# Twelve-head attention by tiles of six heads x 21 query rows instead of by single heads

### What does this kernel compute?

```python
h = _layernorm(x, ln1_g, ln1_b)
qkv = (h @ qkv_w.T).reshape(b, n, 3, HEADS, hd).transpose(2, 0, 3, 1, 4)
q, k, v = (qkv[0], qkv[1], qkv[2])
attn = jax.nn.softmax(jnp.einsum('bhnd,bhmd->bhnm', q, k) * scale, axis=-1)
a = jnp.einsum('bhnm,bhmd->bhnd', attn, v)
a = a.transpose(0, 2, 1, 3).reshape(b, n, d)
a = a @ proj_w.T + proj_b
x = x + a
```

### What does the change do?

Two heads' groups of six (HC = 6) are taken in tiles of 21 query rows, so that a score tile has 126 rows, one row per head and query, by 288 keys: 14 tiles per batch and group, 112 in all. GpSimd lays out the tile's queries six times, each masked to one head. The weights stay undivided; each head's values get a column of ones beside their 16 columns, so that row 16 of the output is the sum. The tile of weights is transposed in three blocks of 126 rows x 96 keys; ScalarE and VectorE take turns in copying it out. The outputs of four heads are transposed back, divided by their sums on VectorE, and laid in `y96`; the projection then goes by two groups of 96 rows, and its bias is added to `z` by GpSimd ahead of the attention. The loops of the attention are written out instead of looped on the chip. The diff, with the removed functions left out (they are shown above):

```diff
--- before.py
+++ after.py
@@ -72,6 +72,11 @@
...
+HC = H // CK
+RB = 21
+BT = (N + RB - 1) // RB
+NK = B * HG
+NU = B * CK * BT
...
@@ -82,7 +87,7 @@
...
+LD_FUSED = 16 * (1 + 3 + 4 + 4 + 2 + 6 + 4 + 3)
...
@@ -149,12 +154,10 @@
...
-        P4 = [big[0:CP, NT * N * j:NT * N * (j + 1)].rearrange("p (i n) -> p i n", i=NT) for j in range(8)]
...
+        PT = [big[0:CP, NT * HC * N * i:NT * HC * N * (i + 1)].rearrange("p (c h n) -> p c h n", c=NT, h=HC)
+              for i in range(3)]
+        P_rows = [yT[0:HC * RB, N * i:N * (i + 1)] for i in range(4)]
+        o_sum = [yT[:, N * (4 + i):N * (5 + i)] for i in range(2)]
...
@@ -174,7 +177,9 @@
...
+        wproj = sb("wproj", [128, HG, C])
+        wproj96 = sb("wproj96", [CP, CK, C])
+        o_rec = sb("o_rec", [CP, NT, 4])
...
@@ -182,6 +187,7 @@
...
+        qb = [q.rearrange("p k m -> p (k m)")[0:CP, :] for q in qg]
...
@@ -225,9 +231,6 @@
...
-        sumh = sb("sumh", [CP, 4, NT])
...
@@ -286,16 +289,18 @@
...
@@ -326,6 +331,22 @@
...
+        def tile_of(u):
+            bo, t = divmod(u, BT)
+            return bo // CK, bo % CK, t, min(RB, N - RB * t)
+        def output_step(u):
+            b, x = divmod(u - (BT + 3), CK * BT)
+            if b >= 0 and x < NT + 2 and x != NT:
+                return HG * b, min(x, NT)
+            b, x = divmod(u - (CK * BT + 3), CK * BT)
+            if b >= 0 and x < 2 * NT + 4:
+                G, x = divmod(x, NT + 2)
+                if x != NT:
+                    return HG * b + 1 + G, min(x, NT)
+            return 0, None
...
@@ -596,7 +617,7 @@
...
-                project(b, oT, wproj[0], R_P0)
+                project(b, oT, wproj, R_P0)
                 free_banks()
...
@@ -604,70 +625,76 @@
             qkv96(7, wqkv96[1])
             free_banks()
...
+            def row_scores(u):
+                b, o, t, n = tile_of(u)
+                pe.wait_ge(mh_q, u + 1)
+                if u >= 3:
+                    pe.wait_ge(mh_exp, u - 2)
+                pe.matmul(bank[u % 3][0:HC * n, 0:N], qb[u % 4][:, 0:HC * n], kT[0:CP, o, N * b:N * b + N],
+                          start=True, stop=True).then_inc(mh_s, 1)
+            def turn_rows(u):
+                b, o, t, n = tile_of(u)
+                pe.wait_ge(mh_exp, u + 1)
+                if u >= 3:
+                    pe.wait_ge(mh_odd if u % 2 == 0 else mh_even, (u - 3) // 2 + 1)
                 for c in range(NT):
...
+                    mm = pe.transpose(bank[3 + u % 3][0:CP, HC * n * c:HC * n * (c + 1)],
+                                      P_rows[u % 4][0:HC * n, CP * c:CP * c + CP], ident[0:HC * n, 0:HC * n])
+                mm.then_inc(mh_t, 1)
+            def outputs(k, c):
+                b, G = divmod(k, HG)
+                last = BT * (CK * b + (4 * G + 3) // HC + 1) - 1
+                if c == 0:
+                    pe.wait_ge(mh_v, 1)
+                    pe.wait_ge(mh_even, (last + 2) // 2)
+                    pe.wait_ge(mh_odd, (last + 1) // 2)
+                    if k:
+                        pe.wait_ge(mh_oc, k)
+                for j in range(4):
+                    o, r = divmod(4 * G + j, HC)
+                    mm = pe.matmul(bank[6][HP * j:HP * j + HP, 0:N], vpad[0:CP, NT * b + c, 4 * G + j, :],
+                                   PT[(CK * b + o) % 3][:, c, r, :], start=(c == 0), stop=(c == NT - 1))
+                if c == NT - 1:
+                    mm.then_inc(mh_o, 1)
+            def turn_outputs(k):
+                if k:
+                    pe.wait_ge(mh_oT, k)
+                pe.wait_ge(mh_oc, k + 1)
                 for i in range(NT):
...
+                    mm = pe.transpose(bank[7][0:CP, 128 * i:128 * i + 128], o_sum[k % 2][:, CP * i:CP * i + CP],
+                                      ident[:, :])
+                mm.then_inc(mh_e, 1)
+            for u in range(NU + 13):
+                if u < NU:
+                    row_scores(u)
+                if 2 <= u < NU + 2:
+                    turn_rows(u - 2)
+                k, part = output_step(u)
+                if part is not None:
+                    if part < NT:
+                        outputs(k, part)
+                    else:
+                        turn_outputs(k)
+            pe.wait_ge(mh_oT, NK)
+            for b in range(B):
+                turn96_of("o", b)
+            for b in range(B):
+                pe.wait_ge(act_evac, free_at[("yT", "o", b, CK - 1)])
                 for i in range(NT):
...
+                    ps = claim(("proj", R_P1, b, i), "dve")
+                    t = NT * b + i
+                    for k in range(CK):
+                        mm = pe.matmul(ps[0:CP, 0:C], yT96[:, k, CP * t:CP * t + CP], wproj96[:, k, :],
+                                       start=(k == 0), stop=(k == CK - 1))
+                    done(mm, "dve")
...
@@ -938,29 +965,37 @@
...
             queries(7, HD ** -0.5)
...
+            def keep_rows(u):
+                b, o, t, n = tile_of(u)
+                i = CK * b + o
+                act.wait_ge(mh_t, u + 1)
+                if i >= 3:
+                    act.wait_ge(mh_o, HG * ((i - 3) // CK) + 2 + (i - 3) % CK)
+                act.activation(PT[i % 3][:, :, :, RB * t:RB * t + n],
+                               bank[3 + u % 3][0:CP, 0:NT * HC * n].rearrange("p (c h n) -> p c h n", c=NT, h=HC),
+                               ACT.Copy).then_inc(mh_even, 1)
+            def keep_outputs(k):
+                act.wait_ge(mh_o, k + 1)
+                if k >= 2:
+                    act.wait_ge(mh_e, k - 1)
+                act.activation(o_sum[k % 2], bank[6][:, 0:N], ACT.Copy).then_inc(mh_oc, 1)
+            for u in range(NU + 13):
+                if 3 <= u < NU + 3 and (u - 3) % 2 == 0:
+                    keep_rows(u - 3)
+                if u < NU:
+                    b, o, t, n = tile_of(u)
+                    act.wait_ge(mh_max, u + 1)
+                    if u >= 4:
+                        act.wait_ge(mh_t, u - 3)
+                    act.activation(P_rows[u % 4][0:HC * n, :], bank[u % 3][0:HC * n, 0:N], ACT.Exp,
+                                   bias=nm[u % 4][0:HC * n, :]).then_inc(mh_exp, 1)
+                k, part = output_step(u)
+                if part == NT - 1:
+                    keep_outputs(k)
+            evac96("o")
...
@@ -1218,40 +1253,41 @@
             for b in range(B):
...
             keys_values(7, head_values)
...
+            def keep_rows(u):
+                b, o, t, n = tile_of(u)
+                i = CK * b + o
+                dve.wait_ge(mh_t, u + 1)
+                if i >= 3:
+                    dve.wait_ge(mh_o, HG * ((i - 3) // CK) + 2 + (i - 3) % CK)
+                dve.tensor_copy(PT[i % 3][:, :, :, RB * t:RB * t + n],
+                                bank[3 + u % 3][0:CP, 0:NT * HC * n].rearrange("p (c h n) -> p c h n", c=NT, h=HC))\
+                    .then_inc(mh_odd, 1)
+            def divide_outputs(k):
+                b, G = divmod(k, HG)
+                dve.wait_ge(mh_e, k + 1)
+                turned = bank[7][0:CP, 0:NT * 128].rearrange("p (i j d) -> p i j d", i=NT, j=4)
+                link(dve.reciprocal(o_rec[:, :, :], turned[:, :, :, HD]))
+                dve.tensor_tensor(y96[:, NT * b:NT * b + NT, 64 * G:64 * G + 64]
+                                  .rearrange("p t (j d) -> p t j d", j=4), turned[:, :, :, 0:HD],
+                                  o_rec[:, :, :].unsqueeze(3).to_broadcast([CP, NT, 4, HD]), ALU.mult)\
+                    .then_inc(mh_oT, 1)
+            for u in range(NU + 13):
+                if 3 <= u < NU + 3 and (u - 3) % 2:
+                    keep_rows(u - 3)
+                if u < NU:
+                    b, o, t, n = tile_of(u)
+                    dve.wait_ge(mh_s, u + 1)
+                    if u >= 4:
+                        dve.wait_ge(mh_exp, u - 3)
+                    dve.tensor_reduce(nm[u % 4][0:HC * n, :], bank[u % 3][0:HC * n, 0:N], AX.X, ALU.max,
+                                      negate=True).then_inc(mh_max, 1)
+                k, part = output_step(u)
+                if part == NT:
+                    divide_outputs(k)
+            dve.wait_ge(bias_added, 1)
             for b in range(B):
                 add_projection(z, b, R_P1)
...
@@ -1599,31 +1635,26 @@
...
+            pool.wait_ge(act_evac, free_at[("u", B - 1, HG - 1)])
+            pool.memset(vpad[0:CP, :, :, HD:HD + 1], 1.0).then_inc(mh_v, 1)
+            pool.wait_ge(ln_y, B * 7 + B)
+            pool.tensor_tensor(z[:, :, :], z[:, :, :],
+                               row[0:CP, R_P1:R_P1 + C].unsqueeze(1).to_broadcast([CP, TT, C]), ALU.add)\
+                .then_inc(bias_added, 1)
+            for u in range(NU):
+                b, o, t, n = tile_of(u)
+                if t == 0:
+                    pool.wait_ge(act_evac, free_at[("qk", 7, b, 0, o)])
+                if u >= 4:
+                    pool.wait_ge(mh_s, u - 3)
+                r0 = N * b + RB * t
```

(57 more changed lines are left out.)

### What does the profiler show before the change?

How to read it: one execution, slowest core, us unless ns; L and a number is a source line. 1 busy time by engine, 2 the same in 40 slices (tenths; PEclk the granted TensorE clock), 3 DMA queues, 4 the chain that set the end, 5 groups by cost and what they waited for, 6 DMA issues and landing times.

```text
span 1137.6 us, 19876 instructions
## 1 busy us (share of the span) xinstructions
PE 947.5 (83%) x6304; PEld 741.7 (65%) x6305; DVE 576.8 (51%) x1845; ACT 457.3 (40%) x1376; POOL 246.8 (22%) x369
## 2 busy tenths in 40 slices
PE   5788888699999898997877777893799963993996
PEld 2358758578677585865655555563799952783995
DVE  0395584735344353544577777336533456355334
ACT  0163644126445252541377777300345521230552
POOL 1100000313122231310222222010444411011441
PEclk9899989899999899998999999755899975995998
DMA  9600000200000000000000000009211146023112
GB/s 369 186 1 1 1 1 1 84 1 1 1 1 1 1 0 1 0 1 1 0 1 1 0 1 1 1 3 257 88 45 44 42 104 140 1 73 140 39 45 77
DMA packets 26615, 49.88 MB, mean 44 GB/s; under 512 B 4336, under 2 KB 20256, under 8 KB 25408
## 3 DMA queue, kind: packets, MB, share of 16 engines
q1 hardware_dynamic: 22400, 40.69, 12.1%
q0 software_dynamic: 4160, 8.46, 2.3%
HBM read 41.28 MB, written 7.86 MB: 43 GB/s over the span
## 4 chain that ended last, share of the span: by engine, by line
PE 72%; DVE 18%; issue 4%; DMA 3%; ACT 1%; POOL 1%; SPq 0%; DVEq 0%; ACTq 0%; POOLq 0%
PE bank L550 10%; PE bank L754 7%; PE bank L558 6%; PE bank L717 5%; PE bank L509 4%; PE bank L615 4%; PE bank L526 3%; DVE big L1231 3%; PE bank L727 3%; PE bank L366 3%; PE bank L628 3%; PE bank L516 2%; PE bank L595 2%; PE bank L646 2%; DVE st L1024 2%
## 5 line engine op out<-in xcount | busy, mean ns | idle before, releaser
L550 PE MATMUL bank<-low,qg 96*120 96x288 f32 x464 | 130.3, 407 | 2.7 <-DVE h L1155 2.2
L1550 POOL TENSOR_TENSOR rstd<-ve,mhalf 96x3 f32<-96x3 f32 (+1 forms) x44 | 35.6, 808 | 378.4 <-DVE ve L1030 378.4
L911 ACT ACTIVATE pt<-bank,nm 120x288 f32<-120x288 f32 x116 | 58.0, 500 | 114.8 <-DVE nm L1184 114.8
L1580 POOL TENSOR_TENSOR qg<-low,wlT 96x240 f32<-96x240 f32 x116 | 68.6, 595 | 163.4 <-PE bank L550 138.3
L1184 DVE TENSOR_REDUCE nm<-bank 120x1 f32<-120x288 f32 x116 | 53.1, 458 | 83.9 <-PE bank L550 82.9
L558 PEld LDWEIGHTS bank<-wms,pt 121*96 121x96 f32 x696 | 84.1, 163 | 14.8
L952 ACT ACTIVATE big<-bank,nmh 96x288 f32<-96x288 f32 x144 | 71.0, 495 | 54.3 <-DVE nmh L1240 54.3
L550 PEld LDWEIGHTS bank<-low,qg 96*120 96x120 f32 x464 | 76.9, 184 | 19.3 <-DVE h L1155 3.1
L558 PE MATMUL bank<-wms,pt 121*96 121x120 f32 x696 | 88.8, 266 | 0.0
L754 PE MATMUL bank<-low,big 128*128 x504 | 87.6, 330 | 0.7 <-ACT big L975 0.7
L754 PEld LDWEIGHTS bank<-low,big 128*128 128x128 f32 x504 | 81.6, 190 | 3.8 <-issue 3.7
(11 more groups left out here) (233 smaller groups left out, 1756.5 us busy)
## 6 DMA issues: line engine op xcount, KB each, us to landing
low<-in_ew SPq DMA_DIRECT2D x16, 579.0 KB, 7.4
big<-in_patches SPq DMA_DIRECT2D x8, 1024.0 KB, 14.3
big<-in_ew SPq DMA_DIRECT2D x4, 1152.0 KB, 14.0
big<-in_ew SPq DMA_DIRECT2D x4, 768.0 KB, 20.5
tokens<-y SPq DMA_DIRECT2D x3, 864.0 KB, 19.9
z<-results SPq DMA_DIRECT2D x8, 216.0 KB, 3.9
low<-in_qkv_w SPq DMA_DIRECT2D x2, 768.0 KB, 20.7
big<-in_ew SPq DMA_DIRECT2D x4, 384.0 KB, 12.6
```

What stands on the lines that cost most here:

```text
L550: mm = pe.matmul(bank[u][0:MR, 0:N], qg[u][0:r, k, :], kT[0:r, k, N * b:N * b + N], start=(k == 0), stop=(k == CK - 1))
L911: act.activation(pt[u][0:MR, :], bank[u][0:MR, 0:N], ACT.Exp, bias=nm[u][0:MR, :], accum_out=sums[u][0:MR, :]).then_inc(tk_exp, 1)
L1580: pool.tensor_tensor(qg[u][0:CP, :, :].rearrange("p k (h n) -> p k h n", h=H), qT[0:CP, :, bass.ds(n0, RT)].unsqueeze(2).to_broadcast([CP, ...
```

### How fast was the old version?

| | before |
|---|---|
| device time, median of 3 runs | 1143.56 us (1139.86 to 1145.01) |
| the profiled execution's own time | 1139.38 us |
| its span | 1137.6 us |
| TensorE matmuls busy | 947.5 us, 83% |
| VectorE busy | 576.8 us, 51% |
| ScalarE busy | 457.3 us, 40% |
| GpSimd busy | 246.8 us, 22% |
| mean granted TensorE clock | 0.900 |

### What did the forecast say?

TensorE was taken to set the attention's pace, 124 us against 174, a gain of 50; the projection gains 15. So 1143.6 - 65 gives 1079, said as 1082 us for unseen waits, range 1066 to 1104.

### What happened to the run time?

The edit saved 6.2% of the run time.

| | before | after |
|---|---|---|
| device time, median of 4 runs | 1141.71 us | 1070.15 us (1067.95 to 1071.8) |
| ratio to before, 95% interval | | 0.938 (0.9355 to 0.9406) |
| span of the profiled execution | 1137.6 us | 1067.4 us |
| first score pass of the attention, on the span | 555.04 us | 552.77 us |
| attention, to the end of the last output | 173.9 us | 127.0 us |

What follows compares the result with a forecast made beforehand.

Steps and rivals of the forecast that it cites:

- Attention: 124 us forecast: Attention: TensorE's 115 to 128 us, with filling and some stalls, put at 124 us against 174, a gain of 50.
- VectorE was put at 86 us: Attention: 112 maxima of 0.45 us, 56 copies of about 0.45 us and 12 small divisions, some 86 us.
- ScalarE was put at 87 us: Attention: 112 exponentials of 0.50 us, 56 copies and 12 more, about 87 us.
- GpSimd's masking was put at 0.4 us a tile: Attention: masking 126 columns per tile, 45 us in all, off the path.
- TensorE was to be busy for 115 to 128 us: Attention: tiles 104 us, 12 output rounds 20, turning outputs back about 4, less what passes save back to back.
- A tile was counted with 0.93 us: Attention, TensorE: two score passes of 0.27 us and three transposes of 0.13 us per tile; 112 tiles take 104 us.
- fewer, fuller tiles cut the work of VectorE and ScalarE most: Attention: named source of the lighter load, leaving VectorE some 86 us and ScalarE about 87 us, so TensorE sets the pace.
- each engine wait for the others in turn: Old attention, 174 us: TensorE busy for 136, VectorE 123, ScalarE 119, each waiting for the others in turn.
- Projection: a gain of 15 us forecast: Projection behind the attention, 37 us before: four passes per tile instead of eight, 18 us, plus about 4 for transposing divided outputs.
- waits it could not see: Whole kernel: allowance that raised the forecast from 1079 to 1082 us.
- 18 us even at half clock: Projection: the four remaining passes for each of 12 tiles take 18 us, even with TensorE at half clock.
- The other side: Attention: one tile in flight, some 2.1 us each, makes it 235 us and the kernel about 1190; slower given 0.03.

### Why was the prediction right, and where it was not?

The forecast was 1082 us, in a range from 1066 to 1104 us; measured were 1070.15 us, against 1141.7 us before. Main cause of the 72 us: the division of the attention weights left VectorE and the way from exponential to transpose. In the kernel before, TensorE stood still for 38 us of the 174 us of the attention, and 36.6 us of that ended with VectorE's division. The old kernel with nothing but the division left out (its outputs stay undivided) took 131.6 us for the attention and, in one execution, 1085.6 us in all, against 1142.7: 57 us of gain without a single new tile, 42 in the attention and 16 in the projection behind it, where the clock did not fall. The changed kernel still divides, but on the outputs: 12 reciprocals of 229 ns and 12 multiplications of 353 ns, 7 us in all, where the divisions and reciprocals of the weights kept VectorE busy for 56.8 and 7.8 us.

**Attention: 124 us forecast, 127 us measured.** The sizes held in sum. VectorE was put at 86 us for the maxima, the copies and the divisions, and these groups took 50.4, 29.1 and 7 us (a copy took 0.52 us where 0.45 was put, the divisions 7 where the sum leaves some 10; as a union, with overlaps counted once, VectorE was busy for 79 us); ScalarE was put at 87 us, and took 55.6, 27.0 and 4.9 us; GpSimd's masking was put at 0.4 us a tile and took 0.393. TensorE was to be busy for 115 to 128 us, and was for 124 of the 127 us. A tile was counted with 0.93 us and took 0.81. The count divided the durations of groups in the old trace, which hold the end of their last pass, though the next group already runs by then: nine transposes last 0.95 us there, but what follows them starts 0.78 us after they do. A tail of 7 us, in which the last eight heads' outputs are made, turned and divided in series, with 2.7 us of waits, took part of that back.

**What the forecast named as the source was not the main one.** It said that fewer, fuller tiles cut the work of VectorE and ScalarE most, and took the division's disappearance along without a price. It also had each engine wait for the others in turn, where 36.6 of TensorE's 38 us ended with one instruction, the division. That the time of the attention came out right although its cause was read wrong is in part luck: with TensorE's passes as the limit, the sum does not ask which waits vanish. Set back to tiles of 96 rows, with all the rest as changed, the kernel took 1087.9 us: the fuller tiles are worth 15 us of attention (141.9 against 127.0). With the fuller tiles and the new order, but the weights divided and their sums read by ScalarE as before, the attention took 154.1 us and the kernel 1094.3. The gains do not add up, as they take away the same waits: the division's removal is worth 42 us of attention alone in the old arrangement and some 24 us in the new one (24.1 by the kernels' times; 27.1 by the attention of the profiled execution, of which 2.6 are a fall of the clock). The new arrangement also has a price that fuller tiles have to pay first: at equal tiles of 96 rows and without division of the weights, it took 141.9 us, and the old one 131.6. Of these 10 us the turning of the outputs is 5.9 us of TensorE's busy time, and the output passes, taken in three parts of eight, show 24.1 us instead of 20.0; the rest was not taken apart.

**Projection: a gain of 15 us forecast, 23.6 us measured.** This is the term that was mis-sized, and its 8.6 us are the largest part of the 12 us by which the forecast was too high. The rest is 3 us that it added for waits it could not see, a base that was 1143.6 us then and 1141.7 us now, and a start of the attention 2.3 us earlier, which is within the spread of the runs, less 3 us that the attention took more; this adds up to within 1 us. The forecast counted "18 us even at half clock" for the passes; they took 8.0 us, because the clock did not fall. The forecast took the half clock of the old projection for a given, where it was a consequence: in the last round of the old attention TensorE was busy for 0.14 and 0.18 us of two microseconds, and some 2 us later the granted clock went from 1.00 to 0.50 and stayed there through 36.6 us of unbroken work. The old kernel with those pauses filled by matmuls that compute nothing of use kept the clock at 1.00 and gained 17.5 us (1125.2 against 1142.7), 16.4 of them between the attention and the gate. So with the old projection the clock is worth some 16 us, and the four passes instead of eight for each tile, with the bias gone from TensorE, are worth 7 more. In the other order it is the reverse: in the changed kernel with the weights divided again the clock fell ahead of the new projection, and the way to the gate took 21.7 us, against 41.0 before and 17.5 with the clock kept. There the smaller projection is worth 19.3 us and the clock 4.2 us. That is more than the 15 us forecast, as the clock came back on the way and the passes took 10.5 us instead of 18. At full clock VectorE, not TensorE, sets the pace there: after the matmuls ended at 689.7 us, its additions and layer norms went on to 696 us.

**The other side did not come.** The forecast named hand-overs that leave only one tile in flight, 2.1 us a tile, as the strongest way to a loss; in the trace a tile starts every 0.81 us, with TensorE busy for 124 of 127 us.

### What carries over to other kernels?

Where a softmax feeds a matmul, put the division behind the matmul: a column of ones beside the values gives the sums, and the long pass over the weights leaves the way. An engine at 71% of busy time (VectorE, 123 of 174 us) can be the cause of most waits of another one at 78%: look at who ended the idle time of the engine that should be full, not at the shares. And before a stretch at half clock is priced, look at the pauses ahead of it: they may be gone after the change, and filling them is a change of its own, here worth 1.6% with no other edit. What it is worth depends on the stretch behind: 16 us ahead of the old projection, 4 us ahead of the new one.

### What did the runs show of the hardware?

TensorE worked without a pause from 730 to 766 us in the old kernel, and the granted clock stayed at 0.50 for all that time, 1.2 of 2.4 GHz; it rose to 1.00 only behind that stretch, between 766 and 768 us, in which TensorE was busy for 1.16 of 2 us. The Trainium skill, "TensorE: Matmul & The Clock Gate", Part 1, tabulates two states, 1.2 and 2.4 GHz; the trace agrees, with 0.50 or 1.00 in every microsecond but those of a change. In the changed kernel with the weights divided again, the clock fell at 700 us within a tail that has the same steps as that of the changed kernel, where it stayed at 1.00 until TensorE waited for the layer norm. It then stayed at 0.50 while TensorE worked without a pause from 708 us, and rose to 1.00 at 717 us, in the middle of that work, where the old projection's 36.6 us of unbroken work had not brought it back. What decides, in the fall and in the rise, was not tested.

VectorE's division was slower while GpSimd masked queries. The timeline of the kernel before, a division by itself and one beside GpSimd:

```profile
571.42 0.92 DVE L1231 TENSOR_SCALAR big<-big,rsh 96x288 f32<-96x288 f32 x3
...
574.54 1.99 POOL L1613 TENSOR_TENSOR big<-low,hmask 96x288 f32<-96x288 f32 x3
575.37 1.61 DVE L1231 TENSOR_SCALAR big<-big,rsh 96x288 f32<-96x288 f32 x3
```

Three divisions take 0.92 us alone and 1.61 us beside GpSimd's masking, and single ones range from 354 to 816 ns. The Trainium skill, "GPSIMD Engine Reference", Specifications, says that GpSimd shares its SBUF interfaces with VectorE and contends with VectorE's instructions in a two-port mode; "VectorE: DVE Perf Modes", Mode 2×_2P, puts a float32 tensor_scalar that reads and writes SBUF in such a mode, and an instruction that reads PSUM not. The traces agree: the divisions go from SBUF to SBUF and took longer, while the maxima, which read PSUM, take 452 ns in the changed kernel beside GpSimd's masking and took 447 before. By 447 ns on average against a median of 364, the contention cost the 144 divisions some 12 us of VectorE's time, an estimate; how much of it was on the way to the transposes was not measured; the changed kernel has no division of weights left in its attention.
